# Windowed attention and routed experts: the spread of place weights as row-tiled fp32 pairs, and products of two places per operation

**Profile.** The page is one execution under the profiler, slowest core; times in us unless marked ns, Lnnn a source line. Parts: engine busy times, 40 slices in busy tenths (PEclk is TensorE's granted clock), DMA queues, the critical chain, the costliest instruction groups (busy, mean ns, idle before and its releaser), DMA issues.

```text
span 456.8 us, 8103 instructions
## 1 busy us (share of the span) xinstructions
PE 370.1 (81%) x2330; PEld 297.1 (65%) x2330; DVE 283.4 (62%) x843; ACT 199.9 (44%) x408; POOL 260.1 (57%) x296
## 2 busy tenths in 40 slices
PE   1845998999898889405399999999999999999800
PEld 1312565776676778304288888888888888788700
DVE  2666779799999987489554444444444444444245
ACT  3743433543232332239055555555555555455400
POOL 3543696685494561139536666666666666666300
PEclk9977798999998999756599999999999999999965
DMA  8462110002202200100101111111111111111079
GB/s 226 104 180 103 47 30 18 0 2 71 69 2 69 63 21 19 41 24 0 30 24 49 48 48 48 48 48 47 48 48 48 48 48 47 42 48 48 29 239 318
DMA packets 26951, 28.44 MB, mean 62 GB/s; under 512 B 3680, under 2 KB 21344, under 8 KB 26912
## 3 DMA queue, kind: packets, MB, share of 16 engines
q1 hardware_dynamic: 21520, 17.75, 13.5%
q0 software_dynamic: 4544, 9.39, 7.4%
q10 hardware_dynamic: 848, 0.80, 0.7%
HBM read 18.98 MB, written 8.95 MB: 61 GB/s over the span
## 4 chain that ended last, share of the span: by engine, by line
PE 60%; DVE 23%; DMA 5%; issue 4%; POOL 3%; ACT 3%; SPq 1%; DVEq 0%; POOLq 0%; ACTq 0%
PE ps_att L1102 13%; PE ps_fw L1093 6%; PE ps_att L1011 5%; PE ps_proj L948 4%; PE ps_proj L1084 4%; PE ps_exp L1084 3%; PE ps_exp L1086 3%; PE ps_proj L1085 3%; PE ps_exp L1085 3%; PE ps_proj L1086 3%; DVE values L778 3%; DVE attn_mem L704 3%; DVE attn_mem L857 2%; DMA xn_mem<-token_rows,slot_meta 2%; PE ps_exp L1002 2%
## 5 line engine op out<-in xcount | busy, mean ns | idle before, releaser
L461 POOL DMA_INDIRECT parts<-values,slot_meta x71 | 69.9, 985 | 51.7 <-ACT values L611 50.7
L454 POOL DMA_INDIRECT xn_mem<-token_rows,slot_meta x71 | 69.2, 975 | 26.8 <-issue 21.0
L908 DVE TENSOR_TENSOR soft_b<-soft_a,ps_exp 128x512 f32<-128x512 f32 x71 | 48.8, 688 | 53.5 <-ACT soft_a L598 48.4
L1102 PE MATMUL ps_att<-w_sb,hidT 128*128 x568 | 75.2, 275 | 0.6 <-ACT values L611 0.5
L1102 PEld LDWEIGHTS ps_att<-w_sb,hidT 128*128 128x128 f32 x568 | 69.0, 192 | 0.9 <-issue 0.9
L1011 PEld LDWEIGHTS ps_att<-wo_sb,values 128*128 128x128 f32 x448 | 57.2, 196 | 14.6 <-DVE values L778 7.7
L1011 PE MATMUL ps_att<-wo_sb,values 128*128 128x128 f32 x448 | 61.0, 283 | 3.3 <-DVE values L778 3.0
L598 ACT ACTIVATE soft_a<-ps_proj 128x512 f32<-128x512 f32 x71 | 42.5, 598 | 45.1 <-PE ps_proj L1086 45.1
L604 ACT COPY hidT<-ps_fw 128x512 f32<-128x512 f32 x71 | 41.6, 585 | 38.0 <-PE ps_fw L1093 37.9
L888 DVE CAST hi_mem<-ps_tr 128x128 fp32r<-128x128 f32 x71 | 20.7, 291 | 51.1 <-PE ps_tr L1069 51.1
L778 DVE TENSOR_TENSOR values<-ps_exp,attn_mem 128x512 f32<-128x512 f32 x56 | 37.2, 682 | 14.1 <-PE ps_exp L1003 13.8
(11 more groups left out here) (143 smaller groups left out, 690.7 us busy)
## 6 DMA issues: line engine op xcount, KB each, us to landing
w_raw_mem<-in_w SPq DMA_DIRECT2D x16, 256.0 KB, 3.6
attn_mem<-parts SPq DMA_DIRECT2D x8, 512.0 KB, 7.4
token_rows<-x2n SPq DMA_DIRECT2D x8, 260.0 KB, 3.5
x_tok<-in_x SPq DMA_DIRECT2D x8, 256.0 KB, 6.0
out_y<-x_tok SPq DMA_DIRECT2D x8, 256.0 KB, 5.3
xn_mem<-token_rows,slot_meta POOLq DMA_INDIRECT x71, 2.5
parts<-values,slot_meta POOLq DMA_INDIRECT x71, 2.3
w_raw_mem<-in_conn ACTq DMA_DIRECT2D x1, 504.9 KB, 7.5
```

The lines of the kernel that those rows point to most:

```text
L454: nc.gpsimd.indirect_dma_start(out=xg[r], out_offset=None, in_=token_rows[:, :], in_offset=bass.IndirectOffsetOnAxis(ap=slot_meta[:, s, 0: ...
L461: nc.gpsimd.indirect_dma_start(out=parts[:, :], out_offset=bass.IndirectOffsetOnAxis(ap=slot_meta[:, s, 2:3].bitcast(U32), axis=0), in_=y[ ...
L908: nc.vector.tensor_tensor(hid[:, r % 2, :], sil[:, r % 2, :], ps_up[r % 2][:], ALU.mult).then_inc(hid_ready, 1)
L1102: last = nc.tensor.matmul(ps_y[:, 0:D], hidT[:, r % 2, j * P:(j + 1) * P], w2_sb[:, bass.ds(e, 1), j, :].rearrange("p a d -> p (a d)"), st ...
```

**Timings so far.**

- median of 3 runs: 458.7 us (456.74 to 460.92)
- profiled execution: 458.67 us, span 456.8 us
- busy: TensorE (PE): 370.1 us, 81%
- busy: VectorE (DVE): 283.4 us, 62%
- busy: GpSimd (POOL): 260.1 us, 57%
- busy: ScalarE (ACT): 199.9 us, 44%
- mean granted TensorE clock: 0.912
- value products (L778), VectorE: 56, mean 682 ns
- score products (L704), VectorE: 32, mean 978 ns
- score products (L414), GpSimd: 24, mean 1338 ns

**Reference program.**

```python
xn = layernorm(x)                                   # x: 4 x 1024 x 128
Q, K, V = heads(xn, wq), heads(xn, wk), heads(xn, wv)   # 16 heads of 8
scores = einsum('bhld,bhlwd->bhlw', Q, Kw) / sqrt(8)    # window of 7 places
attn = softmax(scores)
fw = attn * conn                                    # conn: a weight per head and place
fw = fw / (fw.sum(-1) + 1e-9)
x = x + einsum('bhlw,bhlwd->bhld', fw, Vw) @ wo.T + bo
x = x + experts(layernorm(x))                       # 8 experts of 512, best 2 of each token
```

**Change tried.** The weights are kept as one fp32 tile of 128 rows (the last 16 zero), and each place's spread is one fp32 matmul on 32 of its rows. Two places stand in different row groups of TensorE and write the two banks of one PSUM tile; there is only one such tile. VectorE multiplies two places in one operation, for values and for the first four score places; GpSimd makes the last three score products, and adds the two products of each of the first two pairs, so that the output projection takes five units, not seven parts. The three small operations of the expert weights move to ScalarE and GpSimd, one of them into the bias and scale of an activation, and `inv_den` moves into PSUM. The orders of all loops change.

```diff
-        hi_mem = sb("hi_mem", [P, CH], F32R)
-        lo_mem = sb("lo_mem", [P, CH], F32R)
-        fwT_hi, fwT_lo = (t[0:WH, :] for t in (hi_mem, lo_mem))
-        x_hi, x_lo = (t[:, 0:2 * P].rearrange("p (r n) -> p r n", r=2) for t in (hi_mem, lo_mem))
+        fwT = sb("fwT", [P, CH])
+        x_hi, x_lo = (sb(f"x_{n}", [P, 2, P], F32R) for n in ("hi", "lo"))
...
-        ps_exp = [bank(f"ps_exp{i}") for i in range(2)]
+        ps_pair = ctx.enter_context(nc.psum_tensor("ps_pair", [P, 2, 512], F32))
...
+        inv_den = ps_tr[:, NT * WH:NT * WH + NT * H].rearrange("p (t h) -> p t h", t=NT)
...
+        PAIRS = ((0, 1), (2, 3), (4, 5), (6,))
+        LASTS = WIN - FIRSTS
+        UNITS = [0, 2, 0, 1, 2]
...
+        def windows(t, c, js):
+
+            b, o = cols(c)
+            one = t[:, b, o + ORDER[js[0]]:o + ORDER[js[0]] + CH]
+            part, col = one.ap
+            return bass.AP(one.tensor, one.offset, [list(part), [2, len(js)], list(col)])
...
+                if j == FIRSTS:
                     pool.wait_ge(qkv_ready, 3 * (c + 2 if c % CPS < CPS - 1 else c + 1))
+                    if c:
+                        pool.wait_ge(scored, 2 * c)
                 b, o = cols(c)
-                if c and j < FIRSTS:
-                    pool.wait_ge(scored, 2 * c - 1)
-                elif c:
-                    pool.wait_ge(scored, 2 * c)
                 nc.gpsimd.tensor_tensor(prod[:, j, :], queriesT[:, c % 3, :],
                                         keysT[:, b, o + w:o + w + CH], ALU.mult).then_inc(qk_by_pool, 1)
+
+            def add(c, n):
+
+                pool.wait_ge(pv_ready, len(PAIRS) * c + n + 1)
+                nc.gpsimd.tensor_tensor(pv[:, 2 * n, :], pv[:, 2 * n, :], pv[:, 2 * n + 1, :], ALU.add).then_inc(sums_ready, 1)
+
+            def weight_2(c):
+
+                pool.wait_ge(weight_1, c + 1)
+                nc.gpsimd.tensor_tensor(x2n[:, c % 2, :, D + 1], gap_exp[:, c % 2, :], x2n[:, c % 2, :, D], ALU.mult).then_inc(weights_ready, 1)
...
-                on(qk, i + 2, 3)
+                on(qk, i + 2, 4)
+                on(add, i, 0)
                 on(ln2, i - 1)
                 on(weigh, i + 1)
+                on(add, i, 1)
                 on(qk, i + 2, 5)
                 on(qk, i + 2, 6)
+                on(weight_2, i - 2)
                 on(ln1, i + 6)
                 on(add_bias, i + 1)
...
-                nc.scalar.activation(fwT_hi, ps_fw[0:WH, :], ACT.Copy, scale=conn_col[:]).then_inc(fwT_hi_ready, 1)
+                    act.wait_ge(spread_done, len(PAIRS) * c)
...
-                act.wait_ge(gap_ready, c + 1)
+
+                act.wait_ge(best_ready, c + 1)
                 if c >= 2:
                     act.wait_ge(weights_ready, c - 1)
-                nc.scalar.activation(gap_exp[:, c % 2, :], gap[:, c % 2, :], ACT.Exp).then_inc(gap_exp_ready, 1)
+                for t in range(NT):
+                    one, two = (best[:, c % 2, t, k:k + 1] for k in range(K))
+                    last = nc.scalar.activation(gap_exp[:, c % 2, t:t + 1], one, ACT.Exp, scale=-1.0, bias=two)
+                last.then_inc(gap_made, 1)
+                act.wait_ge(gap_made, c + 1)
+                nc.scalar.activation(one_plus[:, c % 2, :], gap_exp[:, c % 2, :], ACT.Identity, bias=1.0).then_inc(gap_exp_ready, 1)
...
                 on(exp, i + 1)
+                on(ln2, i - 1)
                 on(w_hi_out, i + 1)
                 on(gap_out, i - 2)
+                on(fwT_out, i + 1)
                 on(xnT_out, i + 5)
-                on(fwT_out, i + 1)
-                on(ln2, i - 1)
...
-                w = ORDER[j]
-                if j == 0:
+            def qk(c, pair):
+                js = PAIRS[pair]
+                if pair == 0:
                     dve.wait_ge(pads_zero, 1)
 
                     dve.wait_ge(qkv_ready, 3 * (c + 2 if c % CPS < CPS - 1 else c + 1))
-                if c and j < FIRSTS:
-                    dve.wait_ge(scored, 2 * c - 1)
-                elif c:
-                    dve.wait_ge(scored, 2 * c)
-                nc.vector.tensor_tensor(prod[:, j, :], queriesT[:, c % 3, :],
-                                        keysT[:, b, o + w:o + w + CH], ALU.mult).then_inc(qk_ready, 1)
+                    if c:
+                        dve.wait_ge(scored, 2 * c - 1)
+                nc.vector.tensor_tensor(prod[:, js[0]:js[-1] + 1, :],
+                                        queriesT[:, c % 3, :].rearrange("p (a n) -> p a n", a=1).to_broadcast([P, len(js), CH]),
+                                        windows(keysT, c, js), ALU.mult).then_inc(qk_ready, 1)
...
-            def fwT_rest(c):
-                dve.wait_ge(fwT_hi_ready, c + 1)
-                nc.vector.scalar_tensor_tensor(out=fwT_lo, in0=ps_fw[0:WH, :], scalar=conn_col[:], in1=fwT_hi.bitcast(F32),
-                                               op0=ALU.mult, op1=ALU.subtract).then_inc(fwT_ready, 1)
...
-                for t in range(NT):
-                    last = nc.vector.max(best[:, t, :], logit[:, t, :])
-                link(last)
-                for t in range(NT):
-                    last = nc.vector.max_index(best_at[:, (c * NT + t) % HALF, :], best[:, t, :], logit[:, t, :])
                 if c >= 2:
                     dve.wait_ge(gap_exp_ready, c - 1)
-                nc.vector.tensor_tensor(gap[:, c % 2, :], best[:, :, 1], best[:, :, 0], ALU.subtract).then_inc(gap_ready, 1)
+                for t in range(NT):
+                    last = nc.vector.max(best[:, c % 2, t, :], logit[:, t, :])
+                last.then_inc(best_ready, 1)
+                dve.wait_ge(best_ready, c + 1)
+                for t in range(NT):
+                    last = nc.vector.max_index(best_at[:, (c * NT + t) % HALF, :], best[:, c % 2, t, :], logit[:, t, :])
                 link(last)
...
-                link(nc.vector.tensor_scalar(one_plus[:], gap_exp[:, c % 2, :], 1.0, None, ALU.add))
-                link(nc.vector.reciprocal(x2n[:, c % 2, :, D], one_plus[:]))
-                nc.vector.tensor_tensor(x2n[:, c % 2, :, D + 1], gap_exp[:, c % 2, :], x2n[:, c % 2, :, D], ALU.mult).then_inc(weights_ready, 1)
-
-            def pvs(c, w):
-                b, o = cols(c)
-                n = WIN * c + w
+                nc.vector.reciprocal(x2n[:, c % 2, :, D], one_plus[:, c % 2, :]).then_inc(weight_1, 1)
+
+            def pvs(c, pair):
+                js = PAIRS[pair]
+                n = len(PAIRS) * c + pair
                 dve.wait_ge(spread_done, n + 1)
-
-                if n >= PVS:
-                    dve.wait_ge(wo_done, n - PVS + 1)
-                nc.vector.tensor_tensor(pv[:, n % PVS, :], ps_exp[n % 2][:], valsT[:, b, o + w:o + w + CH],
+                if c or pair >= 2:
+                    at = len(UNITS) * c + [-1, 0, 1, 2][pair]
+                    dve.wait_ge(wo_done, at)
+                slot = 2 * (pair % 2)
+                nc.vector.tensor_tensor(pv[:, slot:slot + len(js), :], ps_pair[:, 0:len(js), :], windows(valsT, c, js),
                                         ALU.mult).then_inc(pv_ready, 1)
...
-                for w in range(WIN):
-                    on(pvs, i, w)
-                    on(qk, i + 2 + (w + QLEAD) // WIN, (w + QLEAD) % WIN)
-                    if w == 0:
-                        on(residual, i - 1)
-                        on(ln2, i - 1)
-                    if w == 1:
-                        on(ln1, i + 6)
-                        on(softmax_a, i + 1)
-                    if w == 4:
-                        on(softmax_b, i + 1)
-                        on(gate, i - 2)
-                    if w == 5:
-                        on(choices, i - 2)
-                    if w == 6:
-                        on(weights, i - 2)
-                on(fwT_rest, i + 1)
+                on(pvs, i, 0)
+                on(residual, i - 1)
+                on(ln2, i - 1)
+                on(qk, i + 2, 0)
+                on(softmax_a, i + 1)
+                on(pvs, i, 1)
+                on(qk, i + 2, 1)
+                on(ln1, i + 6)
+                on(softmax_b, i + 1)
+                on(pvs, i, 2)
+                on(gate, i - 2)
+                on(pvs, i, 3)
+                on(choices, i - 2)
+                on(weights, i - 2)
...
-            def spread_w(c, w):
-                if w == 0:
+            def spread_pair(c, pair):
+                n = len(PAIRS) * c + pair
+                if pair == 0:
                     pe.wait_ge(fwT_ready, c + 1)
-                n = WIN * c + w
-                if n >= 2:
-                    pe.wait_ge(pv_ready, n - 1)
-                nc.tensor.matmul(ps_exp[n % 2][:], spread[:, w, :], fwT_hi, start=True, stop=False)
-                nc.tensor.matmul(ps_exp[n % 2][:], spread[:, w, :], fwT_lo, start=False, stop=True).then_inc(spread_done, 1)
-
-            def out_part(c, w):
-                n = WIN * c + w
-                pe.wait_ge(pv_ready, n + 1)
-                if w == 0 and c:
```

(163 more changed lines are left out.)

5 lines of the change are left out of this document (removed).

**Predicted.** VectorE was taken to set the attention stage's pace, TensorE close behind. A step of 13.3 + 3.8 + 0.9 = 18.0 us against 17.7, eight times, adds 2.4 us, with a little more possible: 462 us, between 451 and 473.

**Effect.** Slower: a run takes 8.5% more time than it did.

The changed kernel takes 499.2 us, the kernel before 459.3 us: a ratio of 1.085 (95% interval 1.080 to 1.091). It is 8.5% slower, 39.9 us. Some executions of a kernel run in a slower state; they are left out of every time compared here.

A forecast was written before the change was run, and what follows sets the result against it.

The forecast's parts named there:

- a step of 18.0 us in place of 17.7: Attention stage, eight steps of one chunk: each forecast 18.0 us against 17.7 before, eight times that being 2.4 us.
- 13.3 us of work of VectorE: VectorE's work per attention step, down from 16.62 us without the low half, small operations and some waits.
- 3.8 of its wait at the end of a step: VectorE idle about 3.8 us: a tail of about 6 us, with some 2.2 us of work for it.
- 0.9 beside GpSimd: Attention step: about 0.9 us of VectorE waits beside GpSimd, which makes two more additions.
- a falling clock would lengthen the end of a step: Attention step's tail: it grows if TensorE's granted clock falls in its longer idle times; no size given.
- From the end of the third product to the end of the next chunk's first spread: Attention step's tail: 0.95 + 1.0 + 3.0 + 1.0, about 6 us, with late scores and three output units before the spread.
- The two spreads of a pair were taken to overlap: Attention stage: a pair's two fp32 matmuls of 512 columns, 0.91 us each, were assumed to overlap.

**Why the prediction was wrong.**

The main cause of the 39.9 us is TensorE's granted clock. In the changed kernel it fell from 2.4 to 1.2 GHz (1.00 to 0.50 in the rows) for 10.2 to 13.7 us in each of five steps of the attention stage, 64.7 us in seven steps against 6.8 before. Extra matmuls of 128 rows, put where TensorE waited for scores in six of the eight steps, kept it at 1.00 in five of these, and the kernel took 473.8 us in place of 499.2 although it did more. So the clock is worth at least 25.4 of the 39.9 us.

**Why it costs so much.** VectorE and TensorE take turns through one pair of banks, and from the third spread of a chunk to the first spread of the next every matmul is on the chain of waits. In a step at the low clock the third spread, the choice of experts, the second output unit, the turn of the weights, the last spread, the late scores and three output units took 1.61 + 1.81 + 1.91 + 0.85 + 2.00 + 1.86 + 4.80 = 14.84 us. At the full clock, with the extra matmuls, the same came to 8.40 us. The difference of 6.4 us is that of the steps: 25.41 us in the changed kernel, 18.97 with the extra matmuls.

**What lowers the clock.** Two parts of the change do. Why the chip answers to them as it does stays open.

One part is the spread by matmuls on 32 rows. With the spreads on 128 rows and nothing else changed the clock was low for 17.3 us in the seven steps and the kernel took 481.3 us, though each pair took 1.98 us and not 1.13. The rows alone differ between two runs with extra matmuls, of the same number and columns in the same place: 473.8 us on 128 rows, 492.6 us on 32. With the two passes of before on 112 rows, high and low half, the kernel took 477.6 us. There the clock was still low for 44.2 us, and about 14 of the 21.6 us gained are the clock's, by an estimate from the mean clocks of the two executions (0.869 and 0.844) and the cost in the step above.

The other part is the order with its waits. With the spreads in halves, moving the scores and the choice forward took the low clock from 44.2 to 17.2 us and the time from 477.6 to 463.8 us. With the 32-row spreads the same move gave 483.4 us, but the one trace of it still has the clock low for 58.0 us; there it is not shown how much of the gain is the clock's. A long wait of TensorE is neither needed nor enough: with the scores forward the clock fell in steps whose longest wait up to then was 0.80 us, and with 128-row spreads it stayed at 1.00 through a step with a wait of 2.54 us.

The Trainium skill, "TensorE: Matmul & The Clock Gate", Part 1, says that the low rate is the default and that TensorE's recent activity releases it. The runs agree in so far as the clock had two levels, 0.50 and 1.00, and followed what TensorE was given. If activity is read as the profile's busy share, the trace does not agree: the profile counted TensorE as busy in each microsecond from 127 to 142 us, all but the ends of it at the low level.

Point by point:

- The forecast was a step of 18.0 us in place of 17.7 and 462 us: 13.3 us of work of VectorE, 3.8 of its wait at the end of a step, 0.9 beside GpSimd. This sum is the step that failed: all of TensorE's times in it were those of the full clock, and nothing was put in for a lower one. That a falling clock would lengthen the end of a step was one sentence without a time, and the range up to 473 us left no room for it. From the end of the third product to the end of the next chunk's first spread the forecast was about 6 us; it took 13.0 us at the low clock, and 7.1 us at the full one with the extra matmuls.
- The forecast was also short at the full clock, by work that the sum left out: the choice, an output unit and the turn of the weights stand between the third spread and the last. VectorE's wait at the end of a step was forecast at 3.8 us. At the full clock it was 4.1 to 4.8 us, plus 1.1 ahead of the last product; at the low clock 5.6 to 6.9 us, plus 3.5. A step at the full clock took 19.0 to 19.6 us, 1.0 to 1.6 us more than forecast. Against the 17.7 us before, that is some 10 us over eight steps (an estimate) that come from the new order and spreads and not from the clock.
- VectorE's work was forecast to fall from 16.6 to about 13.3 us a step. It fell to 13.4 to 13.5 in the steps with projections. Right.
- The two spreads of a pair were taken to overlap. They do: 1.13 us for four matmuls of the hardware, where six of full height, three projections, took 2.74 in the kernel before. The Trainium skill, "TensorEngine Tiling (Array Packing)", Key Properties, says that tiles work in parallel; the trace agrees.
- Waits of VectorE beside GpSimd were forecast at 0.9 us a step. The second pair of score products, made while GpSimd adds, took 1.85 us where the first took 1.19, 0.66 us more. The size is near; that GpSimd is the cause was not tested apart.
- One pair of banks, the pairs and GpSimd's sums cost little in the end: with the spreads in halves and the scores and the choice earlier the kernel took 463.8 us, some 5 us over the kernel before. How these 5 us divide was not tried.

**What to carry to other kernels.**

When a change takes work from TensorE, or gives it the same work in narrower matmuls, read the granted clock by step before and after, and put a price on losing it: here TensorE's part of the chain went from 8.40 to 14.84 us a step. The shorter matmul can be the dearer choice if the clock hangs on it: a pair of spreads took 1.13 us on 32 rows and 1.98 on 128, and the kernel was 17.9 us faster with the longer one. In this kernel, where two engines take turns, the slow clock was paid in full at the end of each step; whether a kernel with other work to fill the turns pays less was not run.

**What the runs showed that was not expected.**

- The clock stayed low for 13.7 us in a stretch in which the profile shows TensorE busy throughout; with 128-row spreads a step had at most 6.8 us of low clock.
- Three or six matmuls a step that compute nothing made the kernel 25.4 us faster, and the same ones on 32 rows only 6.6 us.
- A spread that took 1.98 us in place of 1.13 made the kernel 17.9 us faster.
- What the chip counts as activity was not measured apart from these runs and stays open.
